# Issuing the softmax-sum transfers from GpSimd instead of SP

### What does this kernel compute?

```python
def _L0_attn_ref(x, ...):                       # dim 1024, 16 heads of 64, one shared k and v
    xn = _layernorm(x, ln_g, ln_b)
    q, (k, v) = xn @ w_q.T, split(xn @ w_kv.T)
    sim  = where(causal, q k^T * scale, -max)
    attn = softmax(sim)
    out  = (attn @ v) @ w_out.T
    return _layernorm(out, lno_g, lno_b)

def fp4_linear(x, w):                           # both quantised to FP4 in blocks of 16
    return fp4_quant_dequant(x) @ fp4_quant_dequant(w).T

def _L0_ffn_ref(x, w_gate, w_up, w_down):       # 1024 -> 2816 -> 1024
    h = silu(fp4_linear(x, w_gate)) * fp4_linear(x, w_up)
    return fp4_linear(h, w_down)

xn = _layernorm(x)
s = _L0_attn_ref(xn, ...)
g = silu(_L0_ffn_ref(xn, ...))
return x + s * g
```

### Which lines change?

The three helpers move from SP's program to GpSimd's, after its set-up, with their waits and semaphores as they were. Their order among themselves is that of the planner; the other transfers stay on SP in their order.

```diff
@@ make_plan @@
-    sp += [it[1] for it in sorted(spev, key=lambda q: q[0])]
+    spev = [it[1] for it in sorted(spev, key=lambda q: q[0])]
+    po = [it for it in spev if it[0] in ("r1", "r2", "r3")]
+    sp += [it for it in spev if it[0] not in ("r1", "r2", "r3")]
@@ @block.gpsimd, after the set-up @@
+            def spread_sums(n):
+                po.wait_ge(cp_ve, n + 1)
+                if n >= NU:
+                    po.wait_ge(rc_ve, n - NU + 1)
+                for h in range(2):
+                    row = 64 * (1 - h)
+                    po.dma_start(out=rs[:, n % NU, 4 * h:4 * h + 4],
+                                 in_=U[row:row + 1, n % NU, h, :]).then_inc(d_rs[n % NU], 16)
+            def store_recip(n):
+                po.wait_ge(rc_ve, n + 1)
+                if n >= 2:
+                    po.wait_ge(d_rb, 32 * (n - 1))
+                po.dma_start(out=rr_s[n % 2].rearrange("a (p c) -> p a c", c=4),
+                             in_=rr[:, n % NU, :].rearrange("p (a c) -> p a c", c=4)
+                             ).then_inc(o_rr[n % 2], 16)
+            def load_recip(n):
+                po.wait_ge(o_rr[n % 2], 16 * (n // 2 + 1))
+                if n > 0:
+                    po.wait_ge(aon_ve, n)
+                for h in range(2):
+                    po.dma_start(out=rb[64 * h:64 * h + 64, :],
+                                 in_=rr_s[n % 2, h:h + 1, :].broadcast_to([64, 512])
+                                 ).then_inc(d_rb, 16)
+            for it in plan["po"]:
...
@@ @block.sync @@
-            the same three helpers, with sp in place of po, and their three branches in the loop
```

More of the change, by code:

```diff
@@ L422, in make_plan @@
         spev.append((at("sto", n_q - 1) + 12. * i, ("wu", i)))
-    sp += [it[1] for it in sorted(spev, key=lambda q: q[0])]
-    return dict(steps=steps, NE=NE, calls=calls, pe=pe, ve=ve, ac=ac, sp=sp, jobs=jobs,
+    spev = [it[1] for it in sorted(spev, key=lambda q: q[0])]
+    po = [it for it in spev if it[0] in ("r1", "r2", "r3")]
+    sp += [it for it in spev if it[0] not in ("r1", "r2", "r3")]
+    return dict(steps=steps, NE=NE, calls=calls, pe=pe, ve=ve, ac=ac, sp=sp, po=po, jobs=jobs,
                 job_of=job_of, qjobs=qjobs)
@@ L701, in _ @@
             assert n == NPO
+            def spread_sums(n):
[22 more added lines that the diff above has]
+            for it in plan["po"]:
+                if it[0] == "r1":
+                    spread_sums(it[1])
+                elif it[0] == "r2":
+                    store_recip(it[1])
+                else:
+                    load_recip(it[1])
         @block.sync
@@ L773, in load_gu @@
                              in_=src[:, j0:j0 + nj, :, :]).then_inc(d_wgu[i], 16)
[L775 to L802, removed]
             for it in plan["sp"]:
@@ L814, in _ @@
                     store_s(it[1])
[L815 to L820, removed]
                 elif it[0] in ("wg", "wu"):
```

### What does the profiler show before the change?

How to read it: one execution, slowest core, us unless ns; L and a number is a source line. 1 busy time by engine, 2 the same in 40 slices (tenths; PEclk the granted TensorE clock), 3 DMA queues, 4 the chain that set the end, 5 groups by cost and what they waited for, 6 DMA issues and landing times.

```text
span 2447.4 us, 40306 instructions; the slowest of 8 cores (2439.6 to 2447.4 us)
## 1 busy us (share of the span) xinstructions
PE 2228.6 (91%) x12125; PEld 920.6 (38%) x12264; DVE 2103.0 (86%) x2532; ACT 1523.8 (62%) x1842; POOL 4.2 (0%) x20
## 2 busy tenths in 40 slices
PE   3789999999999999989998977999999999999996
PEld 2334333333333333323332223444444444444442
DVE  6688889999989999988999427999899999999985
ACT  0446788899889899989999943333333333333332
POOL 0000000000000000000000000000000000000000
PEclk9889999999999999999999998999999999999998
DMA  7433323232232222344222224343333444333332
GB/s 174 129 71 72 77 70 87 77 93 73 75 91 84 70 70 81 81 110 136 85 73 74 79 65 150 85 103 89 88 85 93 102 94 91 87 84 93 84 82 70
DMA packets 215598, 218.69 MB, mean 89 GB/s; under 512 B 157792, under 2 KB 161888, under 8 KB 214240
## 3 DMA queue, kind: packets, MB, share of 16 engines
q1 hardware_dynamic: 214944, 216.06, 33.9%
q10 hardware_dynamic: 448, 0.03, 0.0%
HBM read 141.59 MB, written 45.88 MB: 77 GB/s over the span
## 4 chain that ended last, share of the span: by engine, by line
PE 34%; DVE 30%; issue 20%; DMA 7%; ACT 7%; DVEq 1%; SPq 1%; POOL 0%; ACTq 0%; POOLq 0%
PE ps_o L1524 7%; PE ps_o L1580 7%; PE ps_o L1582 6%; PE ps_a L1563 4%; PE ps_b L1563 4%; DVE hg L1225 3%; DVE hg L1193 3%; ACT hu L1433 3%; PE ps_o L1632 3%; ACT expb L1380 3%; DMA rb<-rr_s 3%; DVE hu L1241 3%; DVE hm L1198 2%; DMA rr_s<-rr 2%; DVE hq L1248 2%
## 5 line engine op out<-in xcount | busy, mean ns | idle before, releaser
L1380 ACT ACTIVATE expb<-ps_a,nbias 128x1024 bf16<-128x1024 f32 x576 | 616.8, 1071 | 94.7 <-PE ps_a L1563 35.2
L1380 ACT ACTIVATE expb<-ps_b,nbias 128x1024 bf16<-128x1024 f32 (+1 forms) x576 | 589.2, 1023 | 61.4 <-PE ps_b L1563 26.2
L1582 PE MATMUL ps_o<-expb,VhX 128*128 128x512 bf16 (+2 forms) x1146 | 417.6, 367 | 28.1 <-DVE U L1057 11.5
L1580 PE MATMUL ps_o<-expb,VhX 128*128 128x512 bf16 (+3 forms) x1062 | 394.5, 372 | 9.1 <-DVE U L1057 7.5
L1632 PE MATMUL ps_o<-wd_sb,hqT 128*128 128x512 bf16 x1408 | 314.5, 384 | 38.4 <-DMA hqT<-hq 38.4
L1563 PE MATMUL ps_a<-QT,KT 64*128 64x512 bf16 (+1 forms) x1152 | 220.5, 378 | 16.3 <-ACT expb L1380 10.3
L1563 PE MATMUL ps_b<-QT,KT 64*128 64x512 bf16 (+2 forms) x1152 | 213.0, 365 | 10.9 <-ACT expb L1380 6.2
L1632 PEld LDWEIGHTS ps_o<-wd_sb,hqT 128*128 128x128 bf16 x1408 | 137.8, 99 | 209.3 <-issue 52.1
L1603 PE MATMUL ps_a<-wg_sb,xqF 128*128 128x512 bf16 x512 | 196.1, 383 | 10.1 <-ACT hu L1421 10.1
L1603 PE MATMUL ps_b<-wg_sb,xqF 128*128 128x512 bf16 x512 | 195.0, 381 | 5.1 <-ACT hu L1421 5.1
L1580 PEld LDWEIGHTS ps_o<-expb,VhX 128*128 128x128 bf16 x1152 | 111.9, 97 | 226.8 <-issue 209.9
(11 more groups left out here) (134 smaller groups left out, 3272.8 us busy)
## 6 DMA issues: line engine op xcount, KB each, us to landing
x_t<-L_attn_x SPq DMA_DIRECT2D x32, 512.0 KB, 5.3
rb<-rr_s SPq DMA_DIRECT2D x128, 128.0 KB, 4.3
xr<-L_attn_x SPq DMA_DIRECT2D x32, 512.0 KB, 5.0
out<-g_sb SPq DMA_DIRECT2D x32, 512.0 KB, 3.0
qv<-L_ffn_w_gate SPq DMA_DIRECT2D x22, 512.0 KB, 4.1
qv<-L_ffn_w_up SPq DMA_DIRECT2D x22, 512.0 KB, 4.5
qv<-L_ffn_w_down SPq DMA_DIRECT2D x16, 704.0 KB, 5.1
xv<-L_attn_x SPq DMA_DIRECT2D x20, 512.0 KB, 4.6
```

The lines of the kernel that those rows point to most:

```text
L1380: ac.activation(expb[:, e % NB, :, j0:512], simp[:, :, j0:512], AF.Exp, bias=nbias[:, s % 2, w:w + 1]).then_inc(ex_ac, 1)
L1580: pe.matmul(ao0[:, j0:512], VhX[:, k, 0:128], expb[:, e % NB, 0, j0:512], start=(k == 0), stop=(k == kvmax - 1), skip_group_check=True)
L1582: pe.matmul(ao1[:, j0:512], VhX[:, k, 64:192], expb[:, e % NB, 1, j0:512], start=(k == 0), stop=(k == kvmax - 1), skip_group_check=True).t ...
```

### How fast was the old version?

| | before |
|---|---|
| median of 3 runs | 2441.6 us |
| profiled execution's own time | 2448.97 us |
| its span, slowest of 8 cores | 2447.4 us (2439.6 to 2447.4) |
| PE / DVE / ACT / POOL busy | 2228.6 / 2103.0 / 1523.8 / 4.2 us |
| PE / DVE / ACT busy in 300 to 600 us | 288.95 / 274.18 / 267.34 us |
| PE / DVE / ACT busy in 1200 to 1450 us | 220.46 / 165.02 / 220.68 us |
| SP waiting for `U`, `rr`, `rr_s` landed, `AOn` | 247.8 / 148.2 / 141.5 / 7.1 us |

### Did it help?

Slower: a run takes 1.1% more time than it did.

With the five small transfers of a pair issued by GpSimd the kernel is slower: the ratio to the kernel before is 1.0111, 95% interval 1.0081 to 1.0141, which on the 2444.09 us of before in the same comparison is about 2471 us, 27 us more. (The plain median of the five runs, 2628 us, holds three runs in which one die ran at a lower granted clock; the ratio leaves them out. The profiled execution shown here took 2474.74 us, at a granted clock of 0.971 on its slowest core against 0.976 before.)

The account below looks back on a forecast made before the run. The prediction took VectorE's fixed order, waiting on the reciprocal's round trip, to bound the attention. A net 0.7 us over 64 pairs made 45 us, of which a quarter, 12 us, reached the end: 2454 us, range 2415 to 2505 us.

Parts of the forecast that it names:

- VectorE's fixed order: In the attention, about 90 to 1450 us, VectorE, TensorE and ScalarE are nearly full and VectorE's order decides its next start.
- freeing SP from its waits: On SP's queue of loads: little to return, as VectorE idles for the x tiles only 9.7 us in 7 cases.
- the round trip: Reciprocal, store and reload before VectorE's multiplication by rb: their length counts, with VectorE idle for rb 62.8 us in 25 cases.
- GpSimd's price: Issue of the small transfers by GpSimd: two to three times SP's 1.5 us, adding 1.5 to 3 us a pair.
- What a queue of its own returns: Store and reload landings, free of the large tiles: about 1.5 us of the 2.9 us excess a pair.
- the net that the sum used: Per pair, GpSimd's issue against the private queue's return: 0 to 1.5 us more expected, 0.7 us used over 64 pairs.
- the share that reaches the end: Of 45 us more VectorE waiting in the attention, about a quarter reaches the end, 12 us, as other engines hold queued work.
- the right sign: For the whole kernel: slower, with chance 0.51, against 0.15 for no change and 0.34 for faster.
- The rival from the other side: Private queue returns 2.9 us, GpSimd issues like SP, half of 62.8 us waiting goes: near 2415 us; any faster outcome 0.34.

### Why was the prediction right, and which terms were mis-sized?

**The outcome and its main cause.** The kernel became 1.1% slower, about 27 us, because the chain from the reciprocals over their store in DRAM and their reload (the tile `rb`) to VectorE's multiplication became longer, 10.59 instead of 10.15 us per pair in the mean of 512 pairs, and VectorE stood 24.5 us more in front of the multiplications (81.5 instead of 57.0 us). The step that made it longer is the store: GpSimd issued it 0.83 us after the reciprocal in the mean, SP 0.29 us. With the store alone put back on SP, and all else left on GpSimd, it left after 0.17 us, the chain was 10.05 us and the kernel took 0.9978 (0.9953 to 1.0004) of the time before. That it is the late start, and not the longer issue, is read from the traces: from its issue to its landing the store took 3.34 us in the mean with GpSimd and 3.35 us with SP. The reload has the smaller share: with spreading and reload on GpSimd the kernel took 0.9978 and with the spreading alone 0.9928, so it adds 0.5%, the store, from 0.9978 to 1.0111, 1.3%.

**What bounds the kernel there.** The prediction said that VectorE's fixed order decides, that freeing SP from its waits gives little by way of the loads, and that the round trip counts. The runs bear it out. With all five transfers on GpSimd and SP held by the same waits as before, the time stayed at 1.0080 of before (1.0043 to 1.0116); VectorE's wait for the tiles of `x` was 9.7 us before and 6.6 us after on the slowest cores. With an unneeded transfer of 64 bytes put on SP ahead of each store and each reload, the chain was 2.97 us longer and the attention ended 148.4 us later, part of which is a lower granted clock.

**GpSimd's price.** The prediction took two to three times SP's issue time of 1.5 us, so 1.5 to 3 us more per pair. The issue costs almost nothing more: 718 against 376 ns for the store, 530 against 584 ns for half a reload, together 1.78 against 1.54 us. The price lies in what the prediction did not have, the time between the end of a wait and the start of GpSimd's issue. It is 0.5 us longer in the median at the store (0.63 us after the reciprocal, 0.14 us with SP) and again at the reload (0.60 us after the store landed, 0.12 us with SP). In the mean it is 0.54 and 0.33 us, as SP was held at some pairs by other waits, while GpSimd has single late places of its own: two holds of 3.1 to 3.2 us, and stores that stand behind another transfer early on. With the 0.34 us of the store's longer issue that makes 1.2 us. The Trainium skill, "DMA: Bandwidth & Descriptors", section "SWDGE vs HWDGE vs iDMA", says that transfers issued from GpSimd have their descriptors written by software and those of SP by hardware; the trace agrees in that the moved ones stand as `software_dynamic`.

**What a queue of its own returns.** The prediction expected about 1.5 us of the 2.9 us by which median landings lay above the shortest. In the means of 512 pairs the store landed 3.34 us after its issue instead of 3.35, although that issue was 0.34 us longer, and the reload's second half landed 4.99 us after the first one's issue instead of 5.21. So the return was about 0.35 + 0.22 = 0.6 us, an estimate. A further 0.2 us came from the end of the chain, where less time passed between the landing and the multiplication (0.76 instead of 0.96 us). Price and return were both taken too high, and the net that the sum used, 0.7 us a pair, was measured as 0.44.

**The step that was mis-sized most is the share that reaches the end.** The prediction took 0.7 us over 64 pairs, 45 us, and let a quarter of it through, because the other engines hold queued work, which gave 12 us. Of 28 us of chain (0.44 x 64) 20 us reached the end of the attention in the mean of the cores, 0.7 of it. Between the kernel before and the one with the spreading alone on GpSimd the share is 0.58 (12.8 us for 22.2), between the latter and all on GpSimd 0.65 (32.8 us for 64 x 0.79), and with the chain lengthened on SP at most 0.75 on the cores with the higher clock. TensorE and ScalarE do hold work, but not for long: with VectorE busy 274 of 300 us, what it loses by waiting it can't make up. Between the profiles of before and after, 21.4 us were already lost after 56 pairs, with 25.5 us of chain, and nothing more in the last 8, where VectorE was busy only 165 of 250 us before. The slowest core lost more than the mean of the cores, 25.8 against 18.5 us by whole spans, so 20 us of attention in the mean and 27 us of kernel time are no contradiction. With 0.7 in place of a quarter the prediction's own 45 us would have given 31 us.

**How much of it was luck.** The prediction named the right chain and the right sign, with a chance of 0.51. It forecast 12 us more and 27 us came. The two errors, a chain too long and a share too small, partly cancelled, which is why 2454 us lies no farther from 2471. The range of 2415 to 2505 us reached from a gain of 27 us to a loss of 63 us, so that it held says little.

**The rival from the other side.** The prediction's way to a faster kernel was a private queue at SP's price with half of the waiting gone, near 2415 us. A part of the change does go that way: with the spreading alone on GpSimd the kernel took 0.9928 of the time before (0.9904 to 0.9952), and VectorE waited 42.3 us for `rb` instead of 57.0. The spreading has 6.4 us before its reciprocal is due and can leave 0.5 us later for nothing, while SP, which no longer waits for the copy, has the store out 0.18 us after the reciprocal instead of 0.29. This explains 0.11 of the 0.35 us by which the chain was shorter; the other 0.24 us lie behind the store's issue, and their cause was not separated.

**A rival that the traces rule out.** The Trainium skill, "SBUF — State Buffer", section "SBUF: two separate sides", warns that GpSimd cannot write its descriptors while VectorE runs certain fast operations. If that made the loss, the issues would be of very different lengths. The store's issue has a minimum and a median of 718 ns and a maximum of 1262 ns, so it is at most a small part here. Nor does it make the holds of 3.1 to 3.2 us: VectorE's list of work is the same in all these kernels, and the holds fall at other pairs as soon as GpSimd's list is another (counted from 0, at 22 and 43 with all five transfers on it, 32 and 62 with the store on SP, 29 and 56 with the reload on SP).

**What stays open.** Store and reload add up, the spreading does not. Alone on GpSimd it makes the kernel 0.7% faster; beside store and reload it makes it slower, from 1.0033 to 1.0111. The profiles place some of that: in the change the stores of pairs 22 and 43 are held 3.1 to 3.2 us and those of pairs 0, 12 and 13 wait until GpSimd has finished another transfer, while with store and reload alone on GpSimd all five left about 0.6 us after the reciprocal. The chain of these pairs is longer by 1.7, 3.4, 1.6, 0.9 and 1.6 us in the mean of the cores, 9 of the 25 us (0.39 x 64) by which the two kernels' chains differ. The rest was not traced to single places, and no run removed the holds to see their cost. Nor does the mean chain explain small differences: with spreading and store on GpSimd it was 10.11 us, shorter than the 10.15 us of before, and the kernel about 0.5% slower by two runs. No run made GpSimd's issue start earlier with all else the same, so the late start as the cause rests on the traces and on moving the whole store.

### What carries over to other kernels?

Before a transfer is moved to another issuing engine, ask whether its wait or its landing is the tight end: here the spreading, with 6.4 us until it was needed, could move and freed the store behind it, while the store and the reload, with the next step hanging on them, could not. The time to compare is from the releasing instruction's end to the start of the issue, not the length of the issue, and it is paid at every link of a round trip. Where an engine in fixed order is about 90% busy, as VectorE here (274 of 300 us), do not count on a quarter of what a chain on it gets longer: here 0.58 to 0.75 of it reached the end.

### What did the runs show of the hardware?

GpSimd began the store or the spreading 0.61 to 0.63 us after the instruction that released it, SP 0.13 to 0.14 us, in the medians of every profile here in which nothing was put ahead of it, and the reload 0.59 to 0.61 us after the store landed, SP 0.12 us; the lengths of the issues were alike (530 and 584 ns) or 342 ns apart (718 and 376 ns).

GpSimd was held for 2 to 3 us more than that at places that are fixed by the program, on all 8 cores: at the stores of pairs 22 and 43 with all transfers on it (3.1 and 3.2 us after the reciprocal), and again there with SP keeping its waits; with the store back on SP at the spreading of pair 32 and the reload of pair 62 (3.6 us each after what released them), and with the reload back on SP at the spreading of pair 29 (2.7 us) and the store of pair 56 (2.6 us). With the spreading alone, or store and reload alone, on GpSimd none was seen. So it moves with GpSimd's list. The Trainium skill, "Runtime: NRT & Kernel Launch", section "Instruction fetch mechanics", says that instruction streams are refilled in blocks of 256 instructions and that this is mostly hidden. A refill is a guess that would fit a hold at even distances. The traces do not bear it out: between the two holds they have 231, 244 and 193 recorded instructions of GpSimd (waits and issues) in the three arrangements, and no run tested it. The cause of the holds stays open.
